# A hybrid of two attentions and two expert layers on 8 cores: half transposes over shared bank pairs in the first attention, output projections tile by tile

## The chip, the cores and the metric

The kernel runs on the 8 cores of one Trainium2 chip. Every core takes two of the 16 sequences and works on them alone, without exchange with the others. The metric is the device time of the slowest core in microseconds. A core has TensorE (matmuls, transposes and weight loads; it writes to PSUM), VectorE, ScalarE, GpSimd and queues for DMA. In the rows they are PE (PEld for the weight loads), DVE, ACT, POOL and SP. PSUM has 8 banks of 128 partitions by 512 floats.

## The reference

A sequence `x` has 512 rows of 128. Four layers follow each other, each on the layer norm of the stream, each added to it:

```
x = x + attn_a(ln(x)); x = x + ffn(ln(x)); x = x + attn_b(ln(x)); x = x + ffn(ln(x))

attn_a(x): 16 heads of 64: q, k, v = x@Wq, x@Wk, x@Wv
           softmax(q k^T / 8, causal) v  -> x + heads @ Wo
attn_b(x): 16 heads of 8 with biases: softmax((q k^T / sqrt(8)) * exp(-alpha*|i-j|)) v -> heads @ Wo.T + bo
ffn(x):    softmax gate over 8 experts, the best 2, their 128x128 layers mixed by the gates
```

All inputs and the output are in float32.

## The kernel before

**Stages.** A core's two sequences are the lanes 0 and 1. `run` (line 291) deals out numbered slots: a head, 64 units of the first attention with some slots of lag, a tail (output projection, norm, expert layer), the same again for the second attention. Lane 1 does in slot t what lane 0 did in slot t - 4 (`OFFSET`). Each engine runs the whole list in this order by itself, with semaphores between engines; so the order of each queue is the order of the code.

**The first attention.** A unit is one head and one tile of 128 queries, `n = 4*head + tile`; the causal mask leaves it 128, 256, 384 or 512 keys. In step t, TensorE makes the scores of unit t (`scores_a`, line 1120: three matmuls of a high and a low part, 64 rows each; the two lanes have heads of different parity, so their matmuls alternate between the upper and the lower 64 rows of the array), then the transposes of unit t - 3 (`turn_a`, line 1135: a 128x128 block at a time, 1 to 4 blocks), then, in `rest_a`, work of every few steps: the projection of the next query or key part (`project_part`, lines 992 to 994, into bank O, every fourth step), a part of the value projection (`values_a`, the same lines, into O), or values times probabilities of two heads (`values_by_probs_a`, line 1100, into O). VectorE adds the mask to the scores of unit t and takes the row extreme (line 829, a custom pass and a read of its accumulator), lane 0 first, then lane 1. ScalarE takes the exponential of unit t - 1 (line 555), GpSimd scales by the inverse sum (line 419), and ScalarE copies the transposes of unit t - 4 from PSUM (line 547) to `probs_t`. On ScalarE each lane's copy is followed by that lane's exponential and its other copies (of parts, line 526; of value projections out of O, line 515; of products, line 534), then comes the other lane.

**Banks.** Each lane has the bank O and three banks R[lane][0..2]. Step t puts scores into R[2t mod 3] and transposes into R[(2t+1) mod 3]. So the transposes of step t take the bank whose scores of step t - 1 the mask pass has read (wait on `max_ready` of the own lane), and the scores the bank whose transposes of step t - 2 ScalarE has copied (`pta_ready`).

**The output projections.** After the 16 heads `project_a` (line 1165) makes one tile of 128 rows a slot, 8 pairs of heads each, all four tiles into bank O. VectorE waits for all four, then adds them to the residual in one instruction (`first_residual`, line 857), and `deviations` follows: four `bn_stats` (line 702), four aggregations (707), the variance (710); GpSimd raises to the power -1/2 (384), and `normalise` (716) makes four tiles with one signal at the end, on which the four transposes of `transpose_input` (1000) wait. The second attention ends in the same way (`project_b`, line 1232, `second_residual`, line 911). Lane 1 does all of it four slots later on the same queues.

## Time and profile before

| | us |
|---|---|
| time, median of 3 runs (lowest to highest) | 422.05 (421.52 to 422.06) |
| the profiled execution | 422.35 |
| its span on the slowest core, core 0 | 420.3 |
| spans of the 8 cores | 416.6 to 420.3 |
| TensorE busy | 380.1 |
| ScalarE busy | 266.6 |
| VectorE busy | 249.4 |
| GpSimd busy | 194.2 |

The first scores of the first attention start at 24.9 us of the span and the last at 189; the expert layer and the way to the second attention take until 252, the second attention until 379, its output projection and the last expert layer the rest. Busy shares are an average over these stages. Matmuls are pipelined and the profile models their ends, so the spacing of starts says more about TensorE than the duration of one matmul (a matmul of 0.27 us can start every 0.11 us). In the timeline, neighbouring instructions of a line and shape on one engine are merged into a row, with the number of them and the time from the first start to the last end.

### The profile page before, as it was taken

The numbers are of one execution on the slowest core, as the hardware profiler recorded it, in microseconds if no ns is written. First come the engines' busy times: TensorE is split into PE (matmuls) and PEld (weight loads), VectorE is DVE, ScalarE is ACT, GpSimd is POOL, SyncE is SP. The second block draws the span as 40 slices with busy tenths as digits, with TensorE's granted clock in tenths as the row PEclk, the third lists the DMA queues.
The fourth block names the chain that finished last, engine by engine and source line by source line (L and its number), as shares of the span: only waits on it lengthen the run. The fifth ranks groups of instructions, "written<-read, shape, count | busy, mean of one in ns | idle before, by whom it ended". The sixth has DMA issues, their size and how long they took to land.

```text
span 420.3 us, 9034 instructions; the slowest of 8 cores (416.6 to 420.3 us)
## 1 busy us (share of the span) xinstructions
PE 380.1 (90%) x2868; PEld 283.0 (67%) x2868; DVE 249.4 (59%) x985; ACT 266.6 (63%) x692; POOL 194.2 (46%) x315
## 2 busy tenths in 40 slices
PE   1499998999999999999899748999999999996996
PEld 1366765666666666567888635877877877864885
DVE  1876744544554455420367767876776877734684
ACT  1268987988888888873127422765675665662264
POOL 1623433333343334431000439999798797740000
PEclk9999999999999999999999996999999999998699
DMA  6710000000000000000000037212000000000001
GB/s 161 216 41 2 0 2 1 2 2 0 2 2 1 3 2 0 2 2 0 2 2 0 1 84 165 55 46 56 2 3 2 1 3 1 2 2 2 1 2 50
DMA packets 10990, 9.68 MB, mean 23 GB/s; under 512 B 2336, under 2 KB 8384, under 8 KB 10944
## 3 DMA queue, kind: packets, MB, share of 16 engines
q1 hardware_dynamic: 9600, 8.25, 8.1%
q10 hardware_dynamic: 1344, 0.85, 0.8%
q8 instruction: 24, 0.39, 0.4%
q14 instruction: 22, 0.18, 0.1%
HBM read 4.38 MB, written 0.52 MB: 12 GB/s over the span
## 4 chain that ended last, share of the span: by engine, by line
PE 72%; DVE 8%; issue 8%; ACT 6%; POOL 3%; DMA 2%; SPq 0%; DVEq 0%; POOLq 0%; ACTq 0%
PE R L1214 13%; PE R L1135 8%; PE O L1100 8%; PE R L1203 7%; PE R L1120 7%; PE O L1178 7%; PE O L992 3%; ACT units L555 3%; PE O L1165 3%; PE O L993 2%; PE O L994 2%; DMA tokens<-in 2%; PE O L1030 2%; PE R L992 2%; DVE tokens L716 2%
## 5 line engine op out<-in xcount | busy, mean ns | idle before, releaser
L419 POOL TENSOR_SCALAR units<-units,inverse_sum 128x128 f32<-128x128 f32 (+3 forms) x128 | 66.4, 532 | 105.2 <-DVE inverse_sum L818 104.7
L582 ACT ACTIVATE probs_t<-R 128x512 f32<-128x512 f32 x128 | 75.4, 600 | 52.1 <-PE R L1214 46.5
L901 DVE CUSTOM_DVE_ANT_0 units<-R,decay 128x512 f32<-128x512 f32 x128 | 85.6, 690 | 34.9 <-issue 29.8
L829 DVE CUSTOM_DVE_ANT_0 units<-R,causal 128x128 f32<-128x128 f32 (+3 forms) x128 | 57.9, 485 | 70.2 <-issue 43.4
L428 POOL TENSOR_SCALAR units<-units,max_b 128x512 f32<-128x512 f32 x128 | 87.2, 698 | 16.5 <-DVE max_b L901 16.2
L1214 PE MATMUL R<-ident,units 128*128 128x128 f32 x512 | 77.6, 275 | 1.9 <-DVE max_b L901 1.4
L555 ACT ACTIVATE units<-units,neg_max 128x128 f32<-128x128 f32 (+3 forms) x128 | 73.5, 574 | 5.3 <-DVE neg_max L829 5.2
L1214 PEld LDWEIGHTS R<-ident,units 128*128 128x128 f32 x512 | 63.1, 142 | 12.6 <-issue 4.4
L1203 PE MATMUL R<-k_pad,parts 128*128 128x512 f32 x128 | 62.2, 493 | 4.4 <-POOL k_pad L409 4.3
L547 ACT ACTIVATE probs_t<-R 128x128 f32<-128x128 f32 (+3 forms) x128 | 56.2, 444 | 4.1 <-PE R L1135 4.1
L1135 PE MATMUL R<-ident,units 128*128 128x128 f32 x320 | 50.7, 284 | 3.3 <-DVE neg_max L829 2.1
L1120 PE MATMUL R<-k_pad,parts 64*128 64x384 f32 (+3 forms) x384 | 49.6, 350 | 1.7 <-ACT probs_t L547 1.6
L1135 PEld LDWEIGHTS R<-ident,units 128*128 128x128 f32 x320 | 33.9, 141 | 19.1 <-issue 13.1
L1120 PEld LDWEIGHTS R<-k_pad,parts 64*128 64x128 f32 x384 | 30.8, 187 | 16.7 <-issue 13.1
L384 POOL TENSOR_TENSOR rstd<-var_eps,minus_half 128x4 f32<-128x4 f32 x8 | 8.2, 1026 | 68.4 <-DVE var_eps L710 68.4
L1100 PE MATMUL O<-probs_t,tokens 128*64 128x512 f32 (+3 forms) x256 | 38.0, 439 | 0.0
L1203 PEld LDWEIGHTS R<-k_pad,parts 128*128 128x128 f32 x128 | 24.8, 197 | 10.7 <-issue 9.8
L1178 PE MATMUL O<-probs_t,heads_a 128*32 128x256 f32 x512 | 30.9, 382 | 0.0
L1100 PEld LDWEIGHTS O<-probs_t,tokens 128*64 128x64 f32 x256 | 17.0, 136 | 19.6 <-issue 16.7
L555 ACT ACTIVATION_READ_ACCUMULATOR units<-units,neg_max 128x1 f32 x128 | 26.9, 210 | 0.0
L409 POOL TENSOR_SCALAR k_pad<-parts,head_rows 128x512 fp32r<-128x512 f32 x32 | 22.2, 695 | 6.4 <-DMA parts<-heads_a 6.4
L1178 PEld LDWEIGHTS O<-probs_t,heads_a 128*32 128x32 f32 x512 | 15.0, 109 | 10.9 <-issue 2.7
(135 smaller groups left out, 547.5 us busy)
## 6 DMA issues: line engine op xcount, KB each, us to landing
parts<-heads_a SPq DMA_DIRECT2D x32, 128.0 KB, 2.4
heads_a<-in SPq DMA_DIRECT2D x2, 512.0 KB, 9.5
tokens<-in SPq DMA_DIRECT2D x2, 256.0 KB, 7.0
probs_t<-in ACTq DMA_DIRECT2D x2, 256.0 KB, 6.7
probs_t<-in SPq DMA_DIRECT2D x2, 256.0 KB, 9.3
wo_sb<-in SPq DMA_DIRECT2D x1, 512.0 KB, 12.2
out<-tokens SPq DMA_DIRECT2D x4, 128.0 KB, 1.9
decay<-in SPq DMA_DIRECT2D x1, 448.0 KB, 6.6
```

Source lines behind the costliest of these rows:

```text
L419: nc.gpsimd.tensor_scalar(probs_a[l][:, m % P_SLOTS[A], 0:cols], probs_a[l][:, m % P_SLOTS[A], 0:cols], inverse_sum[l][:, m:m + 1], 1.0, A ...
L428: nc.gpsimd.tensor_scalar(logits_b[l][:, m % P_SLOTS[B], :], logits_b[l][:, m % P_SLOTS[B], :], -1.0, max_b[l][:, m:m + 1], ALU.mult, ALU. ...
L555: nc.scalar.activation(probs_a[l][:, e % P_SLOTS[A], 0:cols], probs_a[l][:, e % P_SLOTS[A], 0:cols], ACT.Exp, scale=-1.0, bias=neg_max[l][ ...
L582: nc.scalar.activation(probs_tb[l][:, t // 2 % PT_SLOTS_B, :, P * (i % 2):P * (i % 2) + P], turned_bank(l, B, t)[:, :].rearrange("p (j q) ...
L829: nc.vector.tensor_tensor_reduce(out=probs_a[l][:, n % P_SLOTS[A], 0:cols], in0=scores_bank(l, n)[:, 0:cols], in1=causal[:, SEQ - cols:SEQ ...
L901: nc.vector.tensor_tensor_reduce(out=logits_b[l][:, e % P_SLOTS[B], :], in0=scores_bank(l, e)[:, :], in1=decay[:, first:first + SEQ], scal ...
L1100: mm = nc.tensor.matmul(O[l][DK * hh:DK * hh + DK, P * j:SEQ], v_a[l][:, j, DK * (h % V_HEADS):DK * (h % V_HEADS) + DK], probs_t[l][:, h % ...
L1120: mm = nc.tensor.matmul(scores_bank(l, n)[:, 0:cols], q[rows, slot, queries], k[rows, slot, 0:cols], start=(which == 0), stop=(which == 2))
L1135: mm = nc.tensor.transpose(turned_bank(l, A, m)[:, P * j:P * j + P], probs_a[l][:, m % P_SLOTS[A], P * j:P * j + P], ident[:, :])
L1178: mm = nc.tensor.matmul(O[l][ROW * hh:ROW * hh + ROW, HALF * half:HALF * half + HALF], v_b[l][:, j, QUAD * g + hh:QUAD * g + hh + 2, :].re ...
L1203: nc.tensor.matmul(scores_bank(l, n)[:, :], q_stack[l][:, g, P * i:P * i + P], k_pad[l][:, (QUAD * g + hh) % K_SLOTS, :], start=True, stop ...
L1214: mm = nc.tensor.transpose(turned_bank(l, B, m)[:, P * j:P * j + P], logits_b[l][:, m % P_SLOTS[B], P * j:P * j + P], ident[:, :])
```

## The change

**Half transposes.** The three banks of a lane become one half of three bank pairs: `duo[n]` has two banks, `R[lane][n]` is bank `lane` of it. The transposes of a step, of both lanes, go into one pair: the upper 64 rows of a block are transposed into its first bank, the lower 64 rows into its second, as 64 columns each; lane 0 has the columns 0 to 255 of both banks, lane 1 the others. A block is two transposes of 64 rows now, in the halves of the array that the scores use. Since both lanes share banks, the first transposes of a step wait for the mask passes of both lanes, and a copy on ScalarE for the transposes of both lanes. ScalarE does both lanes' copies first, then each lane's exponential and the rest (`both_a`). The rotation of scores and transposes over the three stays (2t and 2t + 1 modulo 3), lane 1 now counting the common step.

**Tile by tile.** Both output projections put tile 0 into O and the tiles 1 to 3 into the lane's R banks, each with a signal of its own. The residual is added one tile at a time, followed by the statistics of the tile before; `normalise` signals each tile, and each transpose of `transpose_input` waits for its own. GpSimd's `first_input` and `second_input` wait for the fourth signal as before.

```diff
-        R = [[pb(f"R{l}{n}") for n in range(3)] for l in LANES]
+        duo = [ctx.enter_context(nc.psum_tensor(f"R{n}", [P, 2, SEQ], f32)) for n in range(3)]
+        R = [[t[:, l, :] for t in duo] for l in LANES]
...
+        def projected_bank(l, i):
+            return R[l][i - 1] if i else O[l]
...
+        def turned_halves(l, m, blocks):
+            at = m + LAG[A] + OFFSET * l
+            return duo[(2 * at + 1) % len(duo)][:, :, HALF * l:HALF * l + HALF_P * blocks]
...
# ScalarE
                     act.wait_ge(ta_done[l], t + 1)
+                    if 0 <= other - LAG[A] - 1 < UNITS:
+                        act.wait_ge(ta_done[1 - l], other - LAG[A])
...
-                    nc.scalar.activation(probs_t[l][:, h % PT_SLOTS_A, 0:i + 1, P * i:P * i + P],
-                                         turned_bank(l, A, t)[:, 0:P * (i + 1)].rearrange("p (j q) -> p j q", q=P), ACT.Copy).then_inc(pta_ready[l], 1)
+                    nc.scalar.activation(probs_t[l][:, h % PT_SLOTS_A, 0:i + 1, P * i:P * i + P].rearrange("p j (a c) -> p a j c", a=2),
+                                         turned_halves(l, t, i + 1).rearrange("p a (j c) -> p a j c", c=HALF_P), ACT.Copy).then_inc(pta_ready[l], 1)
...
+            def both_a(n):
+                for l in LANES:
+                    copy_turned(l, n[l], n[1 - l])
+                for l in LANES:
+                    rest_a(l, n[l])
...
# VectorE
             def first_residual(l):
-                dve.wait_ge(woa_done[l], TILES)
                 dve.wait_ge(x_used[l], 1)
-                nc.vector.tensor_tensor(resid[l][:, :, :], resid[l][:, :, :], O[l][:, :].rearrange("p (i d) -> p i d", d=DIM),
-                                        ALU.add).then_inc(resa_ready[l], 1)
-                dve.wait_ge(resa_ready[l], 1)
+                for i in range(TILES):
+                    dve.wait_ge(woa_done[l], i + 1)
+                    nc.vector.tensor_tensor(resid[l][:, i, :], resid[l][:, i, :], projected_bank(l, i)[:, 0:P], ALU.add).then_inc(resa_ready[l], 1)
+                    if i:
+                        dve.wait_ge(resa_ready[l], i)
+                        statistics(l, resid[l], i - 1)
+                dve.wait_ge(resa_ready[l], TILES)
+                statistics(l, resid[l], TILES - 1).then_inc(ln_step[l], 1)
+                finish_deviations(l, A, 1)
...
# TensorE
             def transpose_input(l, stage, j):
-                pe.wait_ge(normed_ready[l], nth(stage, 2, j + 1))
                 for i in range(TILES):
+                    pe.wait_ge(normed_ready[l], nth(stage, 2 * TILES, TILES * j + i + 1))
...
+            def turn_a(l, n, at, others):
                 m = n - LAG[A]
...
+                for x in others:
+                    if scored_before(x, at) > scored_before(x, at - 1):
+                        pe.wait_ge(max_ready[x], scored_before(x, at))
+                    elif turned_before(x, at - 2):
+                        pe.wait_ge(pta_ready[x], turned_before(x, at - 2))
+                to, of = turned_halves(l, m, i + 1), probs_a[l][:, m % P_SLOTS[A], :]
+                for j in range(i + 1):
+                    for half in range(2):
+                        rows = slice(HALF_P * half, HALF_P * half + HALF_P)
+                        mm = nc.tensor.transpose(to[:, half, HALF_P * j:HALF_P * j + HALF_P], of[rows, P * j:P * j + P], ident[rows, rows])
+                mm.then_inc(ta_done[l], 1)
...
             def project_a(l, tiles):
...
+                    if i == 1:
+                        pe.wait_ge(pta_ready[1 - l], UNITS)
                     for pair in range(PAIRS):
-                        mm = nc.tensor.matmul(O[l][:, P * i:P * i + P], heads_a[l][:, pair, P * i:P * i + P], wo_sb[:, pair, :],
+                        mm = nc.tensor.matmul(projected_bank(l, i)[:, 0:P], heads_a[l][:, pair, P * i:P * i + P], wo_sb[:, pair, :],
                                               start=(pair == 0), stop=(pair == PAIRS - 1))
```

The second residual and projection are changed like the first. Line numbers change: in the changed kernel the scores are at 1179, the transposes at 1198, values by probabilities at 1151, the projections of parts at 1041 to 1043, the copies at 566, the exponential at 579, the first residual at 899.

TensorE in the first attention, from a step with scores of 512 keys to the projections of the next one. `ident,units` are transposes, `k_pad,parts` scores, `parts,wqk_hi` the projection of a part; a bracket names the semaphores that the instruction waits for, with the lane's number. Before:

```order
L1120 MATMUL R<-k_pad,parts 128x512 [waits pta_ready1,pta_ready0]
L1120 MATMUL R<-k_pad,parts 128x512 x5
L1135 MATMUL R<-ident,units 128x128 [waits max_ready0,norm_ready0]
L1135 MATMUL R<-ident,units 128x128 [waits max_ready1,norm_ready1]
L1120 MATMUL R<-k_pad,parts 128x128 [waits qa_split1,pta_ready1,pta_ready0,qa_split0]
L1120 MATMUL R<-k_pad,parts 128x128 x5
L1135 MATMUL R<-ident,units 128x128 [waits max_ready0,norm_ready0]
L1135 MATMUL R<-ident,units 128x128
L1135 MATMUL R<-ident,units 128x128 [waits max_ready1,norm_ready1]
L1135 MATMUL R<-ident,units 128x128
L992 MATMUL O<-parts,wqk_hi 128x512 [waits qa_split0,fused_split]
```

The same place after:

```order
L1179 MATMUL R<-k_pad,parts 128x512 [waits pta_ready1,pta_ready0]
L1179 MATMUL R<-k_pad,parts 128x512 x5
L1198 MATMUL R<-ident,units 128x64 [waits max_ready1,max_ready0,norm_ready0]
L1198 MATMUL R<-ident,units 128x64
L1198 MATMUL R<-ident,units 128x64 [waits norm_ready1]
L1198 MATMUL R<-ident,units 128x64
L1179 MATMUL R<-k_pad,parts 128x128 [waits qa_split1,pta_ready1,pta_ready0,qa_split0]
L1179 MATMUL R<-k_pad,parts 128x128 x5
L1198 MATMUL R<-ident,units 128x64 [waits max_ready1,max_ready0,norm_ready0]
L1198 MATMUL R<-ident,units 128x64 x3
L1198 MATMUL R<-ident,units 128x64 [waits norm_ready1]
L1198 MATMUL R<-ident,units 128x64 x3
```

Each block has become two rows' worth of transposes, and the wait for lane 1's mask has moved from lane 1's transposes to lane 0's first one.

ScalarE in two steps of the first attention (`probs_t<-R` copies, `units,row_sum<-units,neg_max` exponentials, numbers are lanes and banks). Before:

```order
L547 ACTIVATE probs_t0<-R01 128x3x128 [waits ta_done0]
L555 ACTIVATE units0,row_sum0<-units0,neg_max0 128x256 [waits max_ready0]
L547 ACTIVATE probs_t1<-R12 128x3x128 [waits ta_done1]
L555 ACTIVATE units1,row_sum1<-units1,neg_max1 128x256 [waits max_ready1]
L547 ACTIVATE probs_t0<-R00 128x4x128 [waits ta_done0]
```

The same place after:

```order
L566 ACTIVATE probs_t0<-R1 128x2x3x64 [waits ta_done1,ta_done0]
L566 ACTIVATE probs_t1<-R1 128x2x3x64 [waits ta_done0,ta_done1]
L579 ACTIVATE units0,row_sum0<-units0,neg_max0 128x256 [waits max_ready0]
L579 ACTIVATE units1,row_sum1<-units1,neg_max1 128x256 [waits max_ready1]
L566 ACTIVATE probs_t0<-R0 128x2x4x64 [waits ta_done1,ta_done0]
```

Lane 1's copy has moved ahead of lane 0's exponential, and both copies wait for both lanes.

VectorE at lane 0's first output projection, before:

```order
L857 TENSOR_TENSOR resid<-resid,O 128x512 [waits x_used0,woa_done0]
L702 BN_STATS stats<-resid 128x6 [waits resa_ready0]
L702 BN_STATS stats<-resid 128x6 x3
L707 BN_AGGR mean_var<-stats 128x2 [waits ln_step0]
L707 BN_AGGR mean_var<-stats 128x2 x3
```

And after:

```order
L899 TENSOR_TENSOR resid<-resid,O 128x128 [waits woa_done0,x_used0]
L899 TENSOR_TENSOR resid<-resid,R 128x128 [waits woa_done0]
L734 BN_STATS stats<-resid 128x6 [waits resa_ready0]
L899 TENSOR_TENSOR resid<-resid,R 128x128 [waits woa_done0]
L734 BN_STATS stats<-resid 128x6 [waits resa_ready0]
L899 TENSOR_TENSOR resid<-resid,R 128x128 [waits woa_done0]
L734 BN_STATS stats<-resid 128x6 [waits resa_ready0] x2
L749 BN_AGGR mean_var<-stats 128x2 [waits ln_step0]
L749 BN_AGGR mean_var<-stats 128x2 x3
```

The one residual has become four, with the statistics between them; what follows keeps its order.

## Rows read from the trace of the kernel before

**Rows 1.** The page: busy time by engine (1), TensorE clock by fortieths of the span (2).

```profile
PE 380.1 (90%) x2868; PEld 283.0 (67%) x2868; DVE 249.4 (59%) x985; ACT 266.6 (63%) x692; POOL 194.2 (46%) x315
...
PEclk9999999999999999999999996999999999998699
```

**Rows 2.** Engines in one 16-step stretch: us, busy of each, clock, DMA.

```profile
100.72:142.52 41.80, 40.80 (x289) 26.89 (x288) 21.32 (x105) 36.57 (x113) 16.57 (x32) 1.00 0.01 2
```

**Rows 3.** Timeline, five steps: start us, us, engine, line, operation, count, [idle before, releaser].

```profile
108.83 0.96 PE L1120 MATMUL R<-k_pad,parts 64*128 64x512 f32 x6
...
109.72 0.44 PE L1135 MATMUL R<-ident,units 128*128 128x128 f32 x2
...
110.58 0.08 DVE L829 DVE_READ_ACCUMULATOR2_ANT neg_max<- 128x1 f32 x1
...
110.81 0.41 PE L1135 MATMUL R<-ident,units 128*128 128x128 f32 x2 [0.17 <-DVE neg_max L829]
...
111.42 0.41 PE L1135 MATMUL R<-ident,units 128*128 128x128 f32 x2 [0.20 <-DVE neg_max L829]
...
111.59 0.48 PE L992 MATMUL O<-parts,wqk_hi 128*128 128x512 f32 x1
...
113.16 0.62 PE L1120 MATMUL R<-k_pad,parts 64*128 64x256 f32 x6
...
113.72 0.88 PE L1135 MATMUL R<-ident,units 128*128 128x128 f32 x6
...
114.52 0.79 PE L1120 MATMUL R<-k_pad,parts 64*128 64x384 f32 x6
...
114.65 0.08 DVE L829 DVE_READ_ACCUMULATOR2_ANT neg_max<- 128x1 f32 x1
...
115.24 1.09 PE L1135 MATMUL R<-ident,units 128*128 128x128 f32 x8
...
116.26 2.37 PE L1100 MATMUL O<-probs_t,tokens 128*64 128x512 f32 x16
...
118.57 0.50 PE L1120 MATMUL R<-k_pad,parts 64*128 64x512 f32 x2
```

**Rows 4.** Groups by line, weight loads: count, busy us, mean ns, idle before.

```profile
L1135 PEld LDWEIGHTS R<-ident,units 128*128 128x128 f32 x320 | 33.9, 141 | 19.1 <-issue 13.1 <-POOL units L419 3.2
L1120 PEld LDWEIGHTS R<-k_pad,parts 64*128 64x128 f32 x384 | 30.8, 187 | 16.7 <-issue 13.1 <-ACT probs_t L547 0.5 <-DVE k_pad L696 0.5
...
L1165 PEld LDWEIGHTS O<-wo_sb,heads_a 128*128 128x128 f32 x128 | 14.5, 192 | 0.2 <-issue 0.2
```

**Rows 5.** The page, costliest groups (5): the copies of the transposes.

```profile
L547 ACT ACTIVATE probs_t<-R 128x128 f32<-128x128 f32 (+3 forms) x128 | 56.2, 444 | 4.1 <-PE R L1135 4.1
```

**Rows 6.** Timeline, a copy of value projections between two steps.

```profile
129.00 0.96 PE L1120 MATMUL R<-k_pad,parts 64*128 64x512 f32 x6
...
131.59 0.57 ACT L515 ACTIVATE tokens<-O 128x512 f32<-128x512 f32 x1
...
132.31 0.48 PE L992 MATMUL O<-parts,wqk_hi 128*128 128x512 f32 x1 [0.21 <-ACT tokens L515]
```

**Rows 7.** Timeline, first output projection to the transposes of the norm.

```profile
203.31 0.69 DVE L857 TENSOR_TENSOR resid<-resid,O 128x512 f32<-128x512 f32 x1 [11.46 <-PE O L1165]
204.04 0.87 DVE L702 BATCH_NORM_STATS2 stats<-resid 128x6 f32<-128x128 f32 x4
...
207.94 0.66 PE L1000 MATMUL O<-ident,tokens 128*128 128x128 f32 x4 [1.09 <-DVE tokens L716]
...
216.82 0.66 PE L1000 MATMUL O<-ident,tokens 128*128 128x128 f32 x4 [0.53 <-DVE tokens L716]
```

**Rows 8.** Timeline, second output projection to the transposes of the norm.

```profile
382.53 0.69 DVE L911 TENSOR_TENSOR resid<-resid,O 128x512 f32<-128x512 f32 x1 [3.70 <-PE O L1232]
...
387.16 1.11 PE L1000 MATMUL O<-ident,tokens 128*128 128x128 f32 x4 [0.47 <-DVE tokens L716]
...
388.07 1.92 PE L1232 MATMUL O<-bwo_sb,probs_t 128*128 128x128 f32 x8
```

More of the change, by code:

```diff
@@ L82 @@
 STACK_AT = [0, 5, 7, 23]
+HALF_P = P // 2
 HEAD_SLOTS = [8, PAD_FIRST_AT + 2]
@@ L696, in split_part, with statistics, finish_deviations @@
                 nc.vector.tensor_tensor(part_lo(l, c), part_bank(l, c)[:, :], part_hi(l, c).bitcast(f32), ALU.subtract).then_inc(qa_split[l], 1)
+            def statistics(l, src, i):
+                return nc.vector.bn_stats(stats[l][:, i, :], src[:, i, :])
             def deviations(l, stage, j, src):
+                for i in range(TILES):
+                    last = statistics(l, src, i)
+                last.then_inc(ln_step[l], 1)
+                finish_deviations(l, stage, j)
+            def finish_deviations(l, stage, j):
                 steps = 2 * 3
[L701 to L703 removed]
                 dve.wait_ge(ln_step[l], nth(stage, steps, 3 * j + 1))
```

111 lines of the change are left out of this document (62 added, 49 removed).

## The prediction, made before the changed kernel had run

> **What bounds the kernel now.** I read the page's busy shares first: TensorE is busy for 380.1 of 420.3 us [rows 1], but that is a modelled busy share, so I went on to one period of the first attention. In the 16 steps from 100.72 to 142.52 us TensorE is busy 40.80 of 41.80 us, ScalarE 36.57, VectorE 21.32, GpSimd 16.57, at a granted clock of 1.00, so at 2.4 GHz [rows 2]. TensorE sets the pace there and ScalarE is next, with 5 us of room in 42. The timeline of four steps [rows 3] then shows what TensorE's time is made of. I call a step of type 0 to 3 by the query tile whose scores it makes (128, 256, 384 or 512 keys); the transposes of the same step belong to the unit three steps back, so types 0 to 3 have 4, 6, 8 and 2 blocks of 128x128 for both lanes together. Type 0 also has the projections, type 2 the product of values and probabilities.
>
> Three prices come out of [rows 3]. A block: 6 blocks last from 113.72 to 114.52 (0.80 us), 8 from 115.24 to 116.26 (1.02), so 0.11 a block and 0.15 left over for the way into the next kind of work. The scores: 0.55 us with 256 keys (113.16 to 113.72), 0.89 with 512 (108.83 to 109.72), so 0.34 for every 256 keys and 0.21 left over, the first weight load plus the way out to the transposes. The waits: the transposes of type 0 wait for the mask pass (110.81 and 111.42, both named as released by it), the first 0.15 us after the pass of lane 0 ended (110.58 + 0.08).
>
> **The change, part by part.**
>
> *Half transposes, price of a block.* A block becomes two transposes of 64 rows, each with 64 moving columns, on the two halves of the array and into two banks. Pairs on the two halves do run together today: six score matmuls of 512 keys take 0.89 us, three times the 0.21 that 512 columns take at 2.4 GHz plus the 0.21 left over [rows 2, 3]. The load of a transposed block is reported at 141 ns, other loads of 128 columns at 187 (64 rows) and 192 (128 rows) [rows 4], so the load is not what fills the 0.11; the 128 moving columns are, and they halve. Bounds for a block: 0.03, if the load hides as well and only issue is left, to 0.11, if loads set it. I take 0.06, near half of 0.11, and call it c.
>
> The rule that speaks against this: the Trainium skill (TensorE: Matmul & The Clock Gate, section LDWEIGHTS (loading the stationary operand)) gives a weight load 1/1.2 ns for each column whatever its rows, 107 ns for 128 columns. The score loads above agree with it (187 against 192 ns whatever the rows); the transposes' 141 ns does not. By that rule c would be 0.11 and the sum that of the first rival.
>
> *Switches.* Scores and half transposes now use the array in the same way. Where they follow each other, I take both left-over times away, 0.21 and 0.15. After the half transposes a projection or the values still cost the way out, which I take at 0.10 to 0.15 (0.15 in the sums), and where a projection follows (type 0) or a value projection (some of types 2 and 3) this is new.
>
> *The added wait.* The transposes of both lanes now share one pair of banks, so the first of them waits for the mask passes of both lanes, and each copy on ScalarE for the transposes of both lanes. Behind TensorE's wait are queued the projections of type 0 and the values of type 2. In type 2, the masks of the 256-key scores end at 114.73 (114.65 + 0.08); with 0.15 the transposes can start at 114.88, 1.72 after the step at 113.16 instead of 2.08: TensorE itself would be ready at about 1.5, so the mask limits it now. In type 0 the first transposes move from 110.81 to 111.42, 2.59 after 108.83, since 0.61 of lane 1's mask is no longer covered by lane 0's blocks.
>
> *One plain group of four steps*, from the 512-key scores to the next ones, is 118.57 - 108.83 = 9.74 us. After: 2.59 + 4c + 0.15 to the projections, which last 1.57 (111.59 to 113.16), so 4.55 where it was 4.33; then 1.72 + 8c + 0.15 + 2.31 for the values (116.26 to 118.57), 4.66 where it was 5.41. Together 9.21, a gain of 0.53, where blocks and switches alone would give well over 1.5: the rest goes into the wait for the two masks. Groups with value projections: the first half gains 0.60 or 0.75; in the second the projection waits for a copy of O by ScalarE (131.59 + 0.57, then 132.31 [rows 6]), which follows lane 0's mask and exponential as before, so it gains nothing, or 0.15 where lane 1's copy is waited for. 16 steps have two plain and two such groups: 0.53 x 2 + 0.60 + 0.90 = 2.56. Three times that from step 13 to 61: **-7.7**. In the ramp before (two groups, half the blocks) I take -0.8, at the end (one group, three steps with one lane's scores at 0.36 of switches and 0.05 for each of 18 blocks, then nine blocks) -2.4: **-3.2**, bounds -1.5 and -4.
>
> *ScalarE.* Its copies read two banks in runs of 64. No row shows that form; the nearest is the present copy, 444 ns on average [rows 5]. Bounds: the same, or 0.2 us more. I take the same; its room is the 5.2 us of [rows 2] less the 2.6 gained, over 32 copies 0.08 us each.
>
> *First projection, residual and norm by tiles.* Lane 0: residual 0.69 and four statistics 0.87 follow the last tile now (203.31 to 204.91); after, only one residual of 128 columns and one or two statistics, some 0.65, so 0.9 earlier. TensorE waits 1.09 us at 207.94 [rows 7] for the norm; with the transposes following the norm tile by tile the last ends about 0.1 after the norm, not 0.44. That takes the whole 1.1 us. Lane 1 has the same at 216.82 with 0.53 of waiting [rows 7], all of it gone. **-1.6**, bounds -1 and -2. TensorE has work queued on both sides, so this stays.
>
> *Second projection.* The residual begins at 382.53 after four tiles [rows 8]; tile by tile, the chain ends 0.5 earlier, and the four transposes (387.16 to 388.07) end with the norm, 0.5 more; project lane 1 (388.07) follows. **-1.0**, bounds -0.3 and -1.5. The clock is down there (6 in the page's slices [rows 1]) after TensorE's idle stretch, and I leave it so: it may cost or give back 1.5 us by where the stretch falls.
>
> Waits on the fused weights before the first scores, and on the other lane's last copy before tile 1 of the projection, I cost at nothing: the first is already waited for by lane 1's projections, the second lies behind tile 0 of eight pairs. Without that cover each costs below 1 us, once.
>
> *Sum*: -7.7 - 3.2 - 1.6 - 1.0 = -13.5. The profiled execution took 422.35 us with a span of 420.3; so 408.85, and against the median of 422.05, which lies 0.3 below, **408.5 us**.
>
> **The rivals.**
>
> 1. *Loads set the pace of the halves* (c = 0.11). For it: two loads of 128 columns for a block, and score loads that do not get shorter with 64 rows [rows 4]. Against: 141 against 187 ns. A plain group then is 8.49 + 12 x 0.11 = 9.81, nothing gained; the groups with value projections gain about 0.13 and 0.46, so 0.4 in 16 steps, 1.3 in three, with the ramps 2.0, and 2.6 from the projections: **417.4 us**. The page named above is this rule.
>
> 2. *ScalarE takes over.* If copies over two banks cost more, it decides from 0.08 us a copy. At 0.15, its load in 16 steps is 36.57 + 4.8 = 41.4 of 41.80: 1.5 us over all, plus the projections: **418 us**; at 0.2 and above no gain but the projections'. For it: ScalarE is the second engine [rows 2]; against: the same elements are read. The Trainium skill (TensorEngine Tiling (Array Packing), section Performance Considerations, PSUM Bottleneck) warns of just this, that tiling speeds up TensorE and not the way out of PSUM; the 36.57 us agrees that it is next, not that it is reached.
>
> 3. *Slower: the halves run one after the other.* If the two halves of a block do not overlap, each at the present 0.11, c is 0.22: type 2's transposes then start at 0.45 + 1.32 + 0.6 = 2.3, and a plain group is 2.3 + 8c + 0.15 + 2.31 + 2.59 + 4c + 0.15 + 1.57 = 11.7, 2 us more, 30 over the stage: **about 445 us**. It decides from c of about 0.13. Against it: the score pairs do overlap [rows 3]. A part of it, the joint waits costing more than I see, would end near 424.
>
> 4. *The halves change nothing, since the mask and copy chains set the stage*: that is half true in my own sum; in full it leaves 2.6 of the projections: **419.5 us**.
>
> **How the numbers follow.** My forecast with c between 0.03 and 0.09: 0.62. Rival 1: 0.16. Rival 2: 0.08. Rival 3 in whole or part: 0.08. Rival 4: 0.06. With c at 0.03 twelve blocks save 0.36 more a group, some 5 us over the stage: 403.5. The upper end takes in rivals 1 and 2: 418. So 403.5 to 418 leaves out rivals 3 and 4 and little else. About 0.2% (0.8 us) is what can be told from no change. Faster: 0.62 + 0.16 + 0.06 of rival 2 + 0.04 of rival 4 = 0.88; same 0.04; slower 0.08.
>
> **What would show it.** Right: pairs of half transposes start about 0.06 apart, and the scores follow them without a gap; the 256-key step is under 0.9 us where it was 1.36; TensorE idles before the transposes of types 0 and 2 and the release is the mask; plain groups last about 9.2; no wait over 0.3 before the transposes of the two norms. Wrong: pairs 0.11 apart (rival 1) or 0.2 apart (rival 3); ScalarE's copies longer than 0.53 on average, or its busy share near the whole (rival 2); plain groups still at 9.7 with a short block (rival 4). The sum goes wrong as well if the clock falls in the first attention, where TensorE now idles more often.

## The result, and the profile after

The changed kernel took 412.14 us (median of 4 runs, 409.15 to 412.19), the kernel before beside it 422.06 (421.52 to 422.52): ratio 0.9753, 95% interval 0.9712 to 0.9793. A second series gave 411.53 us. Ratios and intervals, here and below, leave out executions in which the cores of one die ran at a lower clock than the others. Forecast were 408.5 us and a range of 403.5 to 418.0: the time lies inside, 3.6 us above the forecast. The profiled execution took 409.15 us with a span of 407.1 on its slowest core, core 6; against the span of before that is -13.2 us, where -13.5 was forecast. So two questions: do the terms hold one by one, and why do the other three runs take 3 us more than the profiled one?

The page of after (busy time by engine, TensorE's clock by fortieths), against [rows 1]:

```profile
PE 361.5 (89%) x3188; PEld 275.0 (68%) x3188; DVE 250.8 (62%) x997; ACT 267.2 (66%) x692; POOL 194.3 (48%) x315
...
PEclk9998999999999999989999997999999999999899
```

One period of 16 steps, against the 41.80 us of [rows 2]; the columns are the same, TensorE, its loads, VectorE, ScalarE, GpSimd, then the clock:

```profile
109.17:149.10 39.93, 35.98 (x370) 25.07 (x369) 21.43 (x104) 36.98 (x113) 16.58 (x33) 1.00 0.01 2
```

The period is 1.87 us shorter. TensorE now idles 4 us of it, and ScalarE is the busier engine (36.98 of 39.93). Where the 4 us lie, the timeline of one and a half groups shows, against [rows 3]:

```profile
101.13 0.71 PE L1198 MATMUL R<-ident,units 64*128 64x64 f32 x16 [0.15 <-DVE neg_max L870]
...
101.51 0.68 DVE L730 TENSOR_TENSOR k_pad<-O,k_pad 128x512 fp32r<-128x512 f32 x1
...
102.29 2.38 PE L1151 MATMUL O<-probs_t,tokens 128*64 128x512 f32 x16 [0.45 <-issue]
...
104.60 0.96 PE L1179 MATMUL R<-k_pad,parts 64*128 64x512 f32 x6
...
105.39 0.28 PE L1198 MATMUL R<-ident,units 64*128 64x64 f32 x4
...
105.48 0.53 PE L1179 MATMUL R<-k_pad,parts 64*128 64x128 f32 x6
...
106.95 0.08 DVE L870 DVE_READ_ACCUMULATOR2_ANT neg_max<- 128x1 f32 x1
...
107.18 0.46 PE L1198 MATMUL R<-ident,units 64*128 64x64 f32 x8 [1.17 <-DVE neg_max L870]
...
107.58 0.50 PE L1041 MATMUL O<-parts,wqk_hi 128*128 128x512 f32 x1
...
109.17 0.62 PE L1179 MATMUL R<-k_pad,parts 64*128 64x256 f32 x6
...
109.64 0.53 PE L1198 MATMUL R<-ident,units 64*128 64x64 f32 x12
...
109.97 0.77 PE L1179 MATMUL R<-k_pad,parts 64*128 64x384 f32 x6
...
110.89 0.71 PE L1198 MATMUL R<-ident,units 64*128 64x64 f32 x16 [0.15 <-DVE neg_max L870]
...
111.54 2.38 PE L1151 MATMUL O<-probs_t,tokens 128*64 128x512 f32 x16
...
113.84 0.96 PE L1179 MATMUL R<-k_pad,parts 64*128 64x512 f32 x6
```

The plain group from 104.60 to 113.84 lasts 9.24 us (before 9.74). The step with 256 keys takes 0.80 us (109.17 to 109.97; 1.36 before): six blocks in 0.33, then the scores without a gap. The transposes of type 0 start 2.58 after the scores at 104.60, those of type 2 (110.89) 1.72 after the scores at 109.17, both released by the mask. All of this is as forecast. One wait is not: at 102.29 the values times probabilities start 0.45 late. The row names no releaser, but that instruction waits among others for lane 1's copies and for VectorE's second subtraction of a part (101.51, lasting 0.68), which still reads lane 1's bank O. Run 8 settles which it is.

The groups by line (count, busy us, mean ns, idle before), against [rows 4, 5]:

```profile
L566 ACT ACTIVATE probs_t<-R 128x128 f32<-128x128 f32 (+3 forms) x128 | 49.3, 443 | 5.1 <-PE R L1198 4.9
...
L1198 PE MATMUL R<-ident,units 64*128 64x64 f32 x640 | 34.1, 229 | 12.7 <-DVE neg_max L870 10.2 <-POOL units L438 1.0
...
L1198 PEld LDWEIGHTS R<-ident,units 64*128 64x128 f32 x640 | 28.9, 140 | 21.5 <-issue 14.8 <-POOL units L438 4.3
```

The copies out of two banks take 443 ns where they took 444, and of the 12.7 us that TensorE idles ahead of the transposes 10.2 are released by the mask. The two norms, against [rows 7, 8]: the transposes at L1049 follow the tiles of the norm, none of the three shown (199.38, 207.62, 376.12) waits.

```profile
199.38 0.68 PE L1049 MATMUL O<-ident,tokens 128*128 128x128 f32 x4
...
207.62 0.60 PE L1049 MATMUL O<-ident,tokens 128*128 128x128 f32 x4
```

```profile
375.32 0.87 PE L1297 MATMUL R<-ident,tokens 128*128 128x128 f32 x4 [2.13 <-DVE tokens L929]
...
376.12 1.24 PE L1049 MATMUL O<-ident,tokens 128*128 128x128 f32 x4
```

The 2.13 us before lane 1's heads, the transposes at L1297, come back below.

**Sections, core by core.** I cut each core's span at the first start of the scores, of the first projection, of the second attention's scores and of the second projection. Cores of one run differ by where TensorE was granted 1.2 instead of 2.4 GHz, so cores alike in that are compared: core 4 of before and core 0 of after have none in the first attention, 6.8 us between the attentions and 3.4 us in the last section.

| us | before, core 4 | after, core 0 | change | forecast |
|---|---|---|---|---|
| first attention, to step 13 | 22.8 | 22.9 | +0.1 | -0.8 |
| steps 13 to 61 | 124.5 | 117.3 | -7.2 | -7.7 |
| step 61 to the first projection | 19.9 | 18.4 | -1.5 | -2.4 |
| first projection to second attention | 58.45 | 56.27 | -2.2 | -1.6 |
| second attention | 129.36 | 129.37 | 0 | 0 |
| second projection to the end | 35.04 | 33.01 | -2.0 | -1.0 |

The last section ends with VectorE's last instruction, 2.5 us ahead of the end of the span. The rows add up to -12.8; the first scores start 0.4 us sooner, and the spans are 418.1 and 404.9, so -13.2 again.

The last row hangs on the cores compared. Cores 6 and 7 of before, with 3.4 us at 1.2 GHz there too, take 34.7, so the gain is 1.7 against them; cores 0 to 3, with 10.2 us, take 36.5 to 36.6, and a core of the changed kernel with 10.2 us takes as long (run 4, 36.4).

### The profile page after: what moved, and what is told of

It reads as the page before. It is cut to its first block, busy times and chain, and to the rows that moved or that the text cites. A ratio compares the mean times of both kernels' runs of the same rounds, so it can differ in the third digit from the quotient of the medians.

```text
span 407.1 us, 9724 instructions; the slowest of 8 cores (404.1 to 407.1 us)
## 1 busy us (share of the span) xinstructions
PE 361.5 (89%) x3188; PEld 275.0 (68%) x3188; DVE 250.8 (62%) x997; ACT 267.2 (66%) x692; POOL 194.3 (48%) x315
## 4 chain that ended last, share of the span: by engine, by line
PE 73%; issue 10%; DVE 8%; ACT 5%; DMA 2%; POOL 1%; SPq 0%; DVEq 0%; ACTq 0%; POOLq 0%
PE R L1286 14%; PE R L1275 8%; PE O L1250 7%; PE O L1151 7%; PE R L1179 6%; PE R L1198 5%; PE O L1041 5%; PE O L1042 3%; PE O L1043 3%; PE R L1237 3%; DMA tokens<-in 2%; PE R L1041 2%; PE O L1081 2%; ACT units L579 2%; PE R L1043 2%
## 5 line engine op out<-in xcount | busy, mean ns | idle before, releaser
L1286 PE MATMUL R<-ident,units 128*128 128x128 f32 x512 | 77.8, 276 | 1.7 <-DVE max_b L947 1.6
L579 ACT ACTIVATE units<-units,neg_max 128x128 f32<-128x128 f32 (+3 forms) x128 | 72.6, 574 | 5.5 <-DVE neg_max L870 5.4
L1286 PEld LDWEIGHTS R<-ident,units 128*128 128x128 f32 x512 | 63.4, 142 | 12.4 <-issue 4.5
L566 ACT ACTIVATE probs_t<-R 128x128 f32<-128x128 f32 (+3 forms) x128 | 49.3, 443 | 5.1 <-PE R L1198 4.9
L1198 PE MATMUL R<-ident,units 64*128 64x64 f32 x640 | 34.1, 229 | 12.7 <-DVE neg_max L870 10.2
L1198 PEld LDWEIGHTS R<-ident,units 64*128 64x128 f32 x640 | 28.9, 140 | 21.5 <-issue 14.8
L1151 PE MATMUL O<-probs_t,tokens 128*64 128x512 f32 (+3 forms) x256 | 39.4, 451 | 1.6 <-issue 1.6
L1151 PEld LDWEIGHTS O<-probs_t,tokens 128*64 128x64 f32 x256 | 18.1, 140 | 20.8 <-issue 17.0
L1250 PEld LDWEIGHTS O<-probs_t,heads_a 128*32 128x32 f32 x512 | 15.0, 110 | 10.9 <-issue 2.7
```

The lines of the kernel that those rows point to most:

```text
L579: nc.scalar.activation(probs_a[l][:, e % P_SLOTS[A], 0:cols], probs_a[l][:, e % P_SLOTS[A], 0:cols], ACT.Exp, scale=-1.0, bias=neg_max[l][ ...
L1151: mm = nc.tensor.matmul(O[l][DK * hh:DK * hh + DK, P * j:SEQ], v_a[l][:, j, DK * (h % V_HEADS):DK * (h % V_HEADS) + DK], probs_t[l][:, h % ...
L1198: mm = nc.tensor.transpose(to[:, half, HALF_P * j:HALF_P * j + HALF_P], of[rows, P * j:P * j + P], ident[rows, rows])
L1250: mm = nc.tensor.matmul(O[l][ROW * hh:ROW * hh + ROW, HALF * half:HALF * half + HALF], v_b[l][:, j, QUAD * g + hh:QUAD * g + hh + 2, :].re ...
L1286: mm = nc.tensor.transpose(turned_bank(l, m)[:, P * j:P * j + P], logits_b[l][:, m % P_SLOTS[B], P * j:P * j + P], ident[:, :])
```

## Experiments

All times are medians; each run has the kernel before beside it on the same chip.

**1. The halves alone.** Projections, residuals, statistics and transposes of the norm as before.

```diff
-            return R[l][i - 1] if i else O[l]
+            return O[l][:, P * i:P * i + P]
...
-                    pe.wait_ge(normed_ready[l], nth(stage, 2 * TILES, TILES * j + i + 1))
+                pe.wait_ge(normed_ready[l], nth(stage, 2 * TILES, TILES * j + TILES))
```

> The changed kernel with the two output projections, their residuals, statistics and the transposes of the norm put back as before; the half transposes, shared waits and ScalarE order stay. My theory: the first attention gives 10 to 11 us (the prediction's -7.7 - 3.2), so about 411.5 us, plain groups of four steps 9.2 to 9.3 us. Rival (the halves change little and the projections carry the gain): 419 or more.

Measured 414.35 us, ratio 0.9829 (0.9793 to 0.9865): -8.0, not -10 to -11. The first attention takes 158.6 us on a core with the clock at full, as in the changed kernel, 8.6 less than before; the prediction's 10.9 was too much mostly by the ramp and the end of the table above (1.9 of 2.3).

**2. The tiles alone**, on the kernel before.

```diff
-                        mm = nc.tensor.matmul(O[l][:, P * i:P * i + P], heads_a[l][:, pair, P * i:P * i + P], wo_sb[:, pair, :],
+                        mm = nc.tensor.matmul(projected_bank(l, i)[:, 0:P], heads_a[l][:, pair, P * i:P * i + P], wo_sb[:, pair, :],
```

> The kernel before with only the second part of the change: both output projections tile by tile with residual, statistics and norm. My theory by the prediction's terms (-1.6 and -1.0): about 419.4 us. The stages of the two traces differ by more there, 2.2 us in the first projection to the second attention and 3.5 us from the second projection to the end: if that is the edit and not the clock, 416.4 us.

Measured 420.37 us, ratio 0.9963 (0.9950 to 0.9976): -1.9. The sections are those of the changed kernel: 56.1 from the first projection (before 58.45), and 33.0 to 33.2 in the last one on five cores. On the other three the last section takes 36.5 to 36.7, and these have the longest spans. So the first projection gains 2.3, more than forecast. The second gains 1.5 to 2.0 on cores with 3.4 us at half clock there and nothing on cores with 10.2 (before 36.5 to 36.6), and one of those ends last.

**3. The shared waits alone**: the order on ScalarE and the waits of the change, with whole blocks of 128 rows in the lane's own bank.

```diff
-                    for half in range(2):
-                        rows = slice(HALF_P * half, HALF_P * half + HALF_P)
-                        mm = nc.tensor.transpose(to[:, half, HALF_P * j:HALF_P * j + HALF_P], of[rows, P * j:P * j + P], ident[rows, rows])
+                    mm = nc.tensor.transpose(to[:, P * j:P * j + P], of[:, P * j:P * j + P], ident[:, :])
```

> The first attention with the shared waits and the ScalarE order of the change, but blocks still transposed whole, 128 rows at a time, each lane into its own bank; projections as before. It prices the waits alone. My theory: lane 1's mask holds up lane 0's transposes in type 0 steps, 0.2 to 0.4 us for a plain group, 12 to 14 groups, so 3 to 5 us slower than before: 425 to 427 us. Rival (shared waits cost nothing, the mask comes in time): 422 us.

Measured 421.7 us, ratio 0.9982 (0.9963 to 1.0001): the rival was right on the time, and my reason only on the plain groups. Its timeline:

```profile
107.44 0.98 PE L1171 MATMUL R<-k_pad,parts 64*128 64x512 f32 x6
...
110.04 0.63 PE L1188 MATMUL R<-ident,units 128*128 128x128 f32 x4 [0.78 <-DVE neg_max L870]
...
117.39 0.96 PE L1171 MATMUL R<-k_pad,parts 64*128 64x512 f32 x6
```

A plain group takes 9.95 us, 0.21 more than before, with the wait for the mask at its place. But a group with value projections takes 11.20 (before 11.35), the first of the three periods 0.9 less (the second 0.3 more, the third 0.1 less), and the whole first attention 166.4 on a core at full clock, 0.8 less than before. What in the new order gives this back was not taken apart. So the halves themselves are worth 7.8 us (166.4 to 158.6), and the shared waits together with the new order on ScalarE cost nothing over the stage.

**4. The changed kernel again.**

> The changed kernel once more, beside the others on one chip: 409 to 412.2 us, the core that ends last having the lower mean clock. If the missing 3.6 us of the forecast are the clock and not the schedule, cores with a mean granted clock of 0.98 or more stay under 408 us of span.

Measured 411.53 us. Core 4 ends last (409.9 us, clock 0.971). Cores with a mean clock of 0.98 or more stay under 408 us, as expected (407.5 at most). Engines and clock in two of core 4's three stretches at half level (the third, 10.2 us from 239.4 on, lies before the second attention), columns as above:

```profile
38.00:41.40 3.40, 3.40 (x25) 2.56 (x25) 0.60 (x4) 2.49 (x10) 1.61 (x3) 0.50 0.01 2
...
375.90:386.10 10.20, 10.20 (x36) 8.69 (x36) 5.97 (x29) 2.58 (x6) 1.01 (x1) 0.50 0.00 1
```

Its first attention takes 159.9 us where the two cores without such a stretch there take 158.7, and its last section 36.4 where the other seven take 32.9 to 33.1. Those have 3.4 us or none at 1.2 GHz in the last section, core 4 has 10.2.

**5. The halves in another order**: for a lane all upper halves of a step, then all lower ones.

```diff
-                for j in range(i + 1):
-                    for half in range(2):
+                for half in range(2):
+                    for j in range(i + 1):
```

> The changed kernel, with the two halves of the blocks of one lane no longer alternating: first all upper halves of a step, then all lower ones. Same instructions, same banks, same waits. My theory: a block costs 0.057 us because its halves run together on the two halves of the array; apart, each half lasts as long as the pair, so blocks go to 0.11 us, a plain group of four steps from 9.25 to about 9.9 us (12 blocks behind the two waits), some 9 us in all: 419 to 421 us. Rival (the pace is that of loads or issue, 0.03 us for every half in either order): 411.5 us, plain group 9.25.

Measured 412.58 us, no change: the time of the rival. Eight blocks take as long as before (111.10 to 111.76 for sixteen halves):

```profile
111.10 0.74 PE L1198 MATMUL R<-ident,units 64*128 64x64 f32 x16
...
111.76 2.37 PE L1151 MATMUL O<-probs_t,tokens 128*64 128x512 f32 x16
```

Yet its single starts still come in pairs: in the step with six blocks at 109.837 and 109.841, 109.892 and 109.896, and so on every 0.06. The lower halves stand three places behind in the queue there and start beside the upper ones all the same. The edit had not taken the pairs apart, and so decided nothing.

**6. One half three times.** This takes the balance away.

```diff
-                    for half in range(2):
+                    for half in (0, 0, 0, 1):
```

> The changed kernel, with every upper half of a block transposed three times and the lower one once (the two extra ones write the same values again). The kernel with the halves in another order left them in pairs in its trace, so this takes the balance away instead. Theory (the two halves of the array each work through their own transposes in order, 0.06 us for one, side by side): a block lasts 0.17 to 0.18 us, a plain group 9.25 + 12 x 0.12 = 10.7 us, some 430 us in all. Rival (one stream in which every half costs 0.03 us): a block 0.115 us, a plain group 9.95 us, about 420 us.

Measured 434.87 us in one run. Timeline of a plain group:

```profile
115.81 0.96 PE L1179 MATMUL R<-k_pad,parts 64*128 64x512 f32 x6
...
118.40 0.93 PE L1198 MATMUL R<-ident,units 64*128 64x64 f32 x16 [0.92 <-DVE neg_max L870]
...
121.30 1.16 PE L1198 MATMUL R<-ident,units 64*128 64x64 f32 x22
...
122.87 1.78 PE L1198 MATMUL R<-ident,units 64*128 64x64 f32 x32
...
124.57 2.38 PE L1151 MATMUL O<-probs_t,tokens 128*64 128x512 f32 x16
...
126.88 0.98 PE L1179 MATMUL R<-k_pad,parts 64*128 64x512 f32 x6
```

Eight blocks, 32 halves, last from 122.87 to 124.57: 0.21 a block with the way out to the values. Inside, the same half starts every 0.062 us and the lone lower one 7 ns behind an upper one: 0.187 a block, not the 0.115 of one stream. So each half of the array works through its own transposes in order, 0.06 us each, and a pair costs one. The plain group lasts 11.07 us, 0.4 more than I expected, as the six blocks of type 1 (121.30) now lie on the path as well.

**7. The projection ahead of the transposes** in type 0 steps, except for a lane whose O holds value projections.

```diff
+                early = [x < UNITS and x % TILES == 0 and x // TILES + 2 < HEADS_A and (x // TILES + 2) % V_HEADS != 1 for x in n]
+                for l in LANES:
+                    if early[l]:
+                        project_part(l, n[l] // TILES + 2)
                 turn_lanes(dict(enumerate(n)), n[0])
```

> The changed kernel, with the projection of the next part put ahead of the transposes in type 0 steps, except for a lane whose bank O still holds value projections. It fills the 1.17 us that TensorE idles there for lane 1's mask. Theory (the mask wait is time of TensorE alone): a plain group falls from 9.25 to 8.3 us, where ScalarE with 8.4 us of work for a group ends it, groups with value projections by 0.3 us; 2 us in 16 steps, 6 to 8 us in all, 404 to 406 us. It should also raise TensorE's load in the first steps, so that fewer cores drop to half clock there. Rival (ScalarE's queue sets the plain group already, the idle time only moves): 411.5 us.

Measured 410.29 us, ratio 0.9720 (0.9673 to 0.9768).

```profile
98.12 0.63 PE L1179 MATMUL R<-k_pad,parts 64*128 64x256 f32 x6
...
104.20 0.53 PE L1179 MATMUL R<-k_pad,parts 64*128 64x128 f32 x6
...
104.66 0.50 PE L1041 MATMUL O<-parts,wqk_hi 128*128 128x512 f32 x1
...
106.24 0.46 PE L1198 MATMUL R<-ident,units 64*128 64x64 f32 x8
...
106.51 0.60 PE L1179 MATMUL R<-k_pad,parts 64*128 64x256 f32 x6
```

From one step with 256 keys to the next it is 8.39 us where it was 9.77: the projection runs while VectorE works on the masks, and the transposes follow without a wait. Groups with value projections gain nothing (10.40 and 10.45). In the first of the two ScalarE has no pause, columns as above:

```profile
114.96:125.36 10.40, 10.09 (x106) 7.09 (x101) 5.78 (x27) 10.40 (x34) 5.21 (x11) 1.00 0.00 0
```

The first attention takes 154.2 to 154.3 us on cores 0 and 2, 4.4 less, and these two have spans of 400.5 and 399.7. The other six fall to half clock near 45 us (I had expected fewer such cores, not more), which costs them 1.4 to 2.9 us there, and five of them have 6.8 or 10.2 us at half clock in the last section too, 2.1 to 3.6 us more. They end at 404 to 408, so that most of the gain isn't seen in the time.

**8. Lane 1's subtraction first** in the step before lane 1's product.

```diff
-                for l in LANES:
+                for l in (LANES[::-1] if n[0] % (V_HEADS * TILES) == 1 else LANES):
                     part_a(l, n[l])
```

> The changed kernel; VectorE subtracts the parts of lane 1 ahead of lane 0's in the one step of 16 after which lane 1's values times probabilities follow. Theory (that product waits for the second subtraction, since bank O of lane 1 is read by it): the plain group that takes 9.75 us falls to 9.27, three times, 1.5 us: 410 us. Rival (the 0.45 us before it have another cause): no change, 411.5 us.

```profile
101.10 0.71 PE L1198 MATMUL R<-ident,units 64*128 64x64 f32 x16 [0.15 <-DVE neg_max L870]
...
101.48 0.68 DVE L730 TENSOR_TENSOR parts<-O,parts 128x512 fp32r<-128x512 f32 x1
...
101.74 2.38 PE L1151 MATMUL O<-probs_t,tokens 128*64 128x512 f32 x16
```

The product starts at 101.74, when the transposes end and before the second subtraction does; the group takes 9.25 us where it took 9.77, three times, and the first attention 157.0 and 157.1 on cores 3 and 7. That settles the 0.45 us wait. The time is 411.65 us, no change against 411.53 and 412.14: just these two cores have 36.6 us in their last section. My theory was right on the wait and wrong on the time.

**9. Both orders together.**

> The changed kernel with both of these orders, the projection ahead of the transposes and lane 1's subtraction first. If the two add up, 403 to 405 us; if ScalarE ends the groups once the projection has moved, the same time as with the projection alone.

Measured 408.63 us, ratio 0.9669 (0.9608 to 0.9730): above the 403 to 405. The group of 9.77 falls to 7.88 and the other plain one to 8.45, so they add up, below the 8.4 that I had taken for ScalarE's bound; but six cores (1, 2, 3, 5, 6, 7) lose time at half clock near 45 us, and four of these (1, 3, 5, 7) have 6.8 or 10.2 us of it in the last section too.

**10. The first steps filled**: the changed kernel, with matmuls whose result is overwritten, where TensorE waits.

```diff
+                bank, split, count = {3: (0, 3, 3), 7: (0, 4, 4), 8: (0, 4, 3)}.get(at, (0, 0, 0))
...
+                    nc.tensor.matmul(O[bank][:, :], wqk_hi[:, 0, 0, :], x_hi[0][:, :], start=True, stop=True)
```

> The changed kernel with ten matmuls more that compute nothing that is used (a part's weights by x into a free bank O), put where TensorE waits in the first steps: three in step 3, four in step 7, three in step 8. Theory (cores drop to half clock between 28 and 48 us because TensorE idles in these steps): no core shows half clock there, the first attention takes 158.6 to 159.3 us on all eight, and the slowest core ends near 406 to 407: 408.5 to 410 us. Rival (the stretches at half clock fall there for another reason): 411.5 to 412.5 us, five of eight cores with such a stretch as before.

The first attention takes 158.6 to 158.7 us on all eight cores. In the two profiles of the changed kernel nine of sixteen cores took 159.9 to 161.4, with one or two stretches at half clock between 29 and 48 us (two of the cores with one near 178 as well). The first steps in two windows, first core 6 of the second of these, then core 7 of the filled kernel with its last section as a third row:

```profile
28.00:38.00 10.00, 8.29 (x71) 6.27 (x70) 6.37 (x34) 8.56 (x29) 4.45 (x9) 0.83 0.01 2
38.00:48.00 10.00, 8.47 (x85) 6.58 (x84) 6.61 (x29) 10.00 (x33) 5.08 (x11) 0.93 0.00 1
```

```profile
28.00:38.00 10.00, 9.66 (x83) 6.61 (x81) 6.71 (x35) 9.46 (x33) 5.36 (x12) 1.00 0.01 3
38.00:48.00 10.00, 8.65 (x103) 6.92 (x104) 6.73 (x29) 10.00 (x32) 4.71 (x9) 1.00 0.01 2
374.20:384.40 10.20, 10.20 (x36) 8.88 (x37) 5.65 (x27) 2.88 (x6) 1.01 (x1) 0.50 0.00 1
```

With TensorE's idle time filled the clock stays at 1.00 (work and clock depend on each other here: 8.29 us in ten at a clock of 0.83, 9.66 at 1.00). But the time is 411.38 us, as without: core 7, which ends last, has 10.2 us at half clock in the last section, 36.7 us in all. The theory of the first steps is right; that they set the median was wrong.

**11. Both orders, first steps filled.** The diffs of 7 and 8, and the fill of 10 with three matmuls in step 3, two in step 7 and six in step 11.

> The two new orders together (projection ahead of the transposes, lane 1's subtraction first) and eleven unused matmuls in TensorE's waits of the first steps: three in step 3, two in step 7, six in step 11 ahead of the second part of the first value projection. Theory as with the filled kernel: the half-clock stretches at 45 us, on five of eight cores so far, go; the first attention takes 152.5 to 154.5 us on all cores and the time falls from 408.6 to 402.5 to 404.5 us. Rival: 408 us or more, the stretches stay or the matmuls delay ScalarE's copies.

Measured 406.43 us, ratio 0.9624 (0.9605 to 0.9644): the stretches at 45 us are gone, the first attention takes 152.7 to 152.8 on six cores (154.4 on two, which are at half clock near 170). The expected 402.5 to 404.5 fails on the last section, which takes 36.3 to 36.6 us on three cores and 35.2 on two. One period of 16 steps, columns as above:

```profile
87.03:124.21 37.18, 35.95 (x370) 25.09 (x370) 21.88 (x104) 36.31 (x113) 16.55 (x33) 1.00 0.01 2
```

37.18 us, 2.75 less than in the changed kernel, and ScalarE with 36.31 and TensorE with 35.95 both nearly fill it. That ScalarE is now the bound fits the group in run 7 in which it has no pause; no run takes work from it.

**12. The last wait filled too.**

```diff
                 if k == 4:
+                    if l == LANES[-1]:
+                        for _ in range(16):
+                            nc.tensor.matmul(R[l][1][:, 0:P], heads_b_t[0][:, 0:P], bwo_sb[:, :], start=True, stop=True)
                     turn_heads_b(l)
```

> The kernel with both new orders and the filled first steps, and 16 unused matmuls more (0.11 us each) in the 2.13 us that TensorE waits before lane 1's transposes of the second attention's heads, after which every core shows half clock for 3.4 to 10.2 us. Theory (the idle time brings the clock down, and the core with the longest stretch sets the time): no core is at half clock between 365 and 385 us, the last section from the second projection takes 31 to 32 us on all cores where it took 32.9 to 36.6, spans 396 to 401, 400 to 403 us in all. Rival (the clock falls there for the many short waits around it, or later for the wait that follows): the stretches stay and the time is 406 to 407 us.

Measured 402.97 us (402.25 to 404.64), ratio 0.9553 (0.9531 to 0.9575): the fastest of all. The stretch from shortly before lane 1's heads on, core 0 without the last fill, then with it:

```profile
368.50:378.70 10.20, 10.20 (x36) 8.83 (x36) 6.21 (x30) 2.83 (x6) 1.01 (x1) 0.50 0.00 1
```

```profile
367.30:370.70 3.40, 3.00 (x25) 2.60 (x25) 1.89 (x8) 1.09 (x2) 0.00 (x0) 1.00 0.00 0
370.70:377.50 6.80, 6.80 (x39) 5.61 (x38) 5.51 (x29) 3.09 (x6) 1.01 (x1) 1.00 0.02 4
```

The last section takes 33.3 us on seven cores, without half clock in it (34.7 on core 4, whose clock falls at 374), no longer up to 36.6; without the fill one core of eight had none there (run 11, core 1). It is not the 31 to 32 I expected: the 16 matmuls last 3.7 us, not 1.8, since each counts as two of 0.11, so lane 1's heads start at 367.36, some 1.2 late. Half as many were not tried.

## Why the prediction was right, and where it was off

**Price of a block.** Taken as 0.06, measured 0.055 to 0.062. Run 6 shows the two halves of the array at work side by side, each with a load of 128 columns every 0.06 us, so that such loads do not set a pace of 0.11. That the moving columns set it is argued, not shown: the recorded load stayed (140 ns, before 141) while the pace halved, but rows and columns were halved together, and no run halves the columns alone. Nor did it follow from the prediction's rows: by its 0.21 us for 512 columns, 128 would take 0.05 and not 0.11. The Trainium skill (TensorE: Matmul & The Clock Gate, section LDWEIGHTS (loading the stationary operand)) has 107 ns for such a load; for these transposes the trace disagrees. The score loads, which the prediction called in agreement with it, agree in not depending on the rows (187 against 192 ns), not in the length. The Trainium skill (TensorEngine Tiling (Array Packing), section Key Properties) says that tiles load and multiply independently of each other; with that run 6 agrees.

**Switches.** The way from the transposes back to scores vanished, as said: four blocks and no more lie between 106.24 and 106.51 in run 7. What I left in, 0.15 from the half transposes to a projection, is 0.13: the same four blocks last from 107.18 to 107.58 in the changed kernel.

**The added wait.** Type 0 at 2.59 (2.58 measured), type 2 at 1.72 (1.72): exact, and the plain group 9.21 (9.24). Run 7, which puts work into the wait of 1.17 us, took 1.38 us out of the one plain group and 0.80 out of the other. Over the whole stage the waits cost nothing net (run 3), which I had not forecast.

**The steady part**, -7.7 against -7.2. The step that failed is "16 steps have two plain and two such groups: 0.53 x 2 + 0.60 + 0.90 = 2.56". In the middle period the groups gave 0.53, 0.89 and 0.48, and one plain group nothing, 1.87 in all: its values wait for VectorE's second subtraction, once the transposes ahead of them are short (run 8). I had looked for the next wait in the mask alone, not in who else reads bank O. The first period gave 2.8 and the last 2.6. Of the 2.8, the waits with the new order on ScalarE give 0.9 without any half transpose (run 3), which stood in no term: that the sum over the three came within 0.5 us is in part luck.

**Ramp and end**, "-3.2, bounds -1.5 and -4": measured -1.3, just outside. In the ramp nothing came. ScalarE is busy there without a break, before as after, while TensorE's busy time falls; that ScalarE sets the ramp is read from this alone. Core 4 of before, then core 0 of the changed kernel, columns as above:

```profile
36.00:48.00 12.00, 11.20 (x79) 8.44 (x79) 8.59 (x42) 12.00 (x42) 6.11 (x12) 1.00 0.01 2
```

```profile
36.00:48.00 12.00, 9.80 (x106) 7.55 (x102) 8.32 (x40) 12.00 (x41) 6.72 (x13) 1.00 0.01 2
```

**Projections.** -1.6 against -2.2, and -1.0 against -1.7 to -2.0 on cores with the short stretch at half clock: both beyond my bounds, though the rows that I read for them (no wait at L1049) came out as said. With the long stretch the second gains nothing.

**The clock.** This is the term that made 409 into 412. I wrote of the last section that the clock "may cost or give back 1.5 us by where the stretch falls". In the kernel before that size is right (35.0 against 36.5). In the changed one it is 3.4 to 3.7 us (33.0 against 36.4 to 36.7), and since the time is that of the slowest of eight cores, one core in eight with the long stretch is enough. In the profiled execution none had it: 409.15. In the other three the last core took 410.1 to 410.2 us at a mean clock of 0.971, as core 4 of run 4 did (409.9, 0.971). That these three had the long stretch too is inferred from that, not traced. The other term, that the clock falls in the first attention where TensorE idles more, did come true on nine of sixteen cores at 1.2 to 2.8 us each. It set the end of the profiled execution, where no core had the long stretch (core 6, the last, takes 161.4 us in the first attention), but not the median: without it run 10 takes 411.38.

**The rivals.** 1 falls with the pace of 0.055 to 0.062 and with run 6. 2 falls with the 443 ns a copy, though ScalarE is the busier engine after the change and fills nearly the whole period of run 11. 3 falls with the paired starts; its price for a long block was about right (run 6: 0.187 a block, 434.87 us; the rival: 0.22, about 445). 4 fits the ramp alone.

What stays open: why the shared waits gave back 0.9 us in the first period, and what decides between 3.4, 6.8 and 10.2 us at half clock in the last section. That the wait before lane 1's heads brings it on is shown by run 12. The two places at half clock go together: in the nine traces of the changed kernel and of its variants in runs 4 to 11, none of the 45 cores with 6.8 us at half clock before the second attention has more than 3.4 in the last section, and 26 of the 27 with 10.2 there have 6.8 or 10.2 in it.

## What to carry to other kernels

Transposes cut to half the rows and columns cost half where both halves of the array have a queue of them; find the next reader of each bank before counting the gain. On several cores compare section by section and cores with the same clock, for the median of the slowest core can hide a whole edit (runs 8 and 10). A wait of TensorE costs twice if its clock falls behind it: work moved into the waits, and unused matmuls where there was none to move, took 412.1 us to 403.0 here.

## What the runs showed of the hardware that was not expected

By the trace, the two halves of the array start transposes out of program order with respect to each other. With three upper halves ahead of one lower in each block (run 6), the lower one of a block starts before the three: in the step at 122.87 the half that carries lane 0's signal, the last of 16 in the program, is the 13th to start. The signal itself waits for all: with three to one, ScalarE's copy starts 0.23 us after the end of that half and 0.10 after the end of the last upper one, and in the changed kernel, where both end together, 0.09 after. The Trainium skill (TensorE: Matmul & The Clock Gate, section The mechanism) says that matmuls start and end in program order; for the signal the runs agree, for the starts run 6 differs.

And TensorE's clock fell to 1.2 GHz after a wait of 2.1 us in an otherwise busy stretch, for 3.4 us on some cores and 6.8 or 10.2 on others of the same run (on one of eight not at all), and on seven of eight cores did not fall when the wait was filled with matmuls that nobody reads.
